# The causal mask of transposed scores: a matmul on TensorE, or a selection on GpSimd

## Chip, cores and metric

The kernel runs on the eight cores of one Trainium2 chip, each core on its own batch row of 512 tokens with 128 features. No core talks to another. The time is that of the slowest core, in microseconds (us) on the device.

## The reference, cut to what matters

Six residual layers follow each other: MLP, latent attention, MLP, FP4 MLP, attention with decay, FP4 MLP. The change is in the second, the latent attention. Per core, with 16 heads and L = 512:

```
q      = einsum('bld,dhk->blhk', x, Wq)
latent = einsum('bld,dc->blc',  x, Wkv_down)          # 32 wide
k, v   = einsum('blc,chk->blhk', latent, Wk_up / Wv_up)
attn   = einsum('bqhd,bkhd->bhqk', q, k) / sqrt(64)
attn   = softmax(where(key <= query, attn, -big))     # causal mask
y      = einsum('bhqk,bkhd->bqhd', attn, v)
x      = x + einsum('bqhd,hdo->bqo', y, Wout)
```

## The kernel before

Everything is written for five engine queues by hand. Semaphores order them; no planner or scheduler does. Both attention layers share their code; `latent` is true in layer 1, where the changed mask is.

The 16 heads form four groups of four (`NG`, `G`), a group has two pairs of heads, and a pair is worked in five **units**, so a group has ten units (0 to 9) and the layer forty. One step n of the loop over `steps(latent)` puts into the queue of TensorE first `natural(n)` and, 11 steps later (`main_lag`), `main(n - 11)`:

- `natural` (L424) makes scores with the query on the partition. VectorE (`top`, L786, reading PSUM) masks them and takes the row maxima. After the five units of a pair `split_top` (L799 a cast, L801 a subtraction, both from SBUF to SBUF, 128x8) splits them in two parts; TensorE turns these (`maxima`, L432), ScalarE copies them out (L678), and a DMA puts them under the queries, so that the second product comes out with its maximum taken off.
- `main` (L448) makes the scores again, transposed: key on the partition, query along the row, only the part on and right of the diagonal. One more matmul (L458, bf16 identity times `mask_k`) adds -1e30 above the diagonal of each 128x128 diagonal tile, one tile (128 columns) in units 0 and 1 of a pair, two tiles (256 columns) in units 2 to 4. ScalarE then takes the exponential of the 512 columns into `probs` (L699, L696) and counts `s.ex`.
- `values(g, j)` (L522, 32 columns of weights) multiplies the probabilities of group g and key tile j (order 0, 1, 3, 2) with the latent rows.
- The denominators: for groups 0 to 2 GpSimd adds the four key tiles together (`sum_tiles`: L935, L938, L941, each waiting for the one ahead of it) and TensorE sums the result over the keys (`sums_of_tiles`, L463). Group 3 goes straight to TensorE (`sums`, L463), key tile by key tile. `sums(3, 0)` stands ahead of `main(39)`, the last unit, in TensorE's queue.

`probs`, and the buffer of the sums, hold two groups. VectorE makes the inverse denominators of groups 0 and 1 (`att_inverse`, L875 to L881) while group 3 is under way; TensorE spreads them (L637) at step 46 and waits for them there. When the last sums are there, VectorE inverts again, TensorE spreads (L637) and projects (L648), and the residual is added.

In a group the first unit index that ends key tile j is given by `KEYS_DONE`; `VALUES_AFTER` is the number of steps after a group's last `main` at which its first `values` stands.

## Time and profile before

| | us |
|---|---|
| median of 3 runs | 261.69 (261.18 to 262.73) |
| the profiled execution, same measure | 261.24 |
| its span, slowest core (core 5) | 259.5 |
| its spans, all cores | 255.1 to 259.5 |
| latent layer's loop of units on core 5, first natural score to last exponential | 43.76 to 100.49 |

The profile is of one execution and one core, core 5. Times count from its first instruction. "Busy" of TensorE is modelled at a matmul's end, since matmuls overlap; the step from one start to the next is the safer reading. An instruction is written as line, output <- inputs, and xN if several equal ones are merged in one row: a matmul in f32 is two passes, and x8 is four matmuls. Lines are those of the kernel before.

### The profile page before, as it was taken

How to read it: one execution, taken by the hardware profiler on the slowest of the kernel's cores; microseconds unless marked ns; L12 is line 12 of the kernel's file. 1: busy time of each engine (PE TensorE's matmuls, PEld its weight loads, DVE VectorE, ACT ScalarE, POOL GpSimd, SP SyncE). 2: the span in 40 equal slices, each digit the busy share in tenths (PEclk: the TensorE clock that was granted, in tenths of full speed). 3: DMA queues.
4: the chain of work that ended last, by engine and by line, in shares of the span. 5: the costliest groups of instructions: out<-in, count | busy, mean ns of one | idle time of the engine just before them, and what ended most of it. 6: DMA issues, size and time to landing. Idle time of an engine off the chain costs nothing.

```text
span 259.5 us, 5102 instructions; the slowest of 8 cores (255.1 to 259.5 us)
## 1 busy us (share of the span) xinstructions
PE 220.9 (85%) x1933; PEld 166.5 (64%) x1933; DVE 183.7 (71%) x662; ACT 99.3 (38%) x193; POOL 113.2 (44%) x116
## 2 busy tenths in 40 slices
PE   7579567989989989979885789989899999997765
PEld 6369425866655657969665757656566566985654
DVE  0445892599887781537899626999988918688990
ACT  2122210328565753037221334565455464302111
POOL 2274799500739380033344204437745374033530
PEclk9859855599999999999999999999999999999997
DMA  5970049342700000030000018000000000000001
GB/s 130 224 215 10 1 68 129 47 77 51 122 6 1 4 1 3 3 38 5 1 0 0 3 39 203 3 2 5 4 3 3 4 1 3 3 0 0 3 0 40
DMA packets 8840, 9.43 MB, mean 36 GB/s; under 512 B 1872, under 2 KB 6032, under 8 KB 8784
## 3 DMA queue, kind: packets, MB, share of 16 engines
q1 hardware_dynamic: 7328, 7.80, 15.7%
q10 hardware_dynamic: 1488, 1.31, 2.1%
q8 instruction: 15, 0.25, 0.4%
q14 instruction: 9, 0.07, 0.1%
HBM read 3.74 MB, written 0.26 MB: 15 GB/s over the span
## 4 chain that ended last, share of the span: by engine, by line
DVE 47%; PE 23%; issue 19%; POOL 5%; DMA 3%; ACT 2%; SPq 0%; POOLq 0%; ACTq 0%; DVEq 0%
DVE bank L786 7%; DVE nmax L786 5%; PE bank L522 4%; DVE arena L910 3%; PE bank L448 3%; DMA x<-in_x 3%; PE bank L463 3%; DVE mm L801 3%; DVE arena L1159 3%; DVE arena L1161 2%; POOL rstd L229 2%; DVE nrm L236 2%; PE bank L648 2%; DVE mm L799 2%; DVE arena L1129 2%
## 5 line engine op out<-in xcount | busy, mean ns | idle before, releaser
L786 DVE CUSTOM_DVE_ANT_0 bank<-bank,mask_q 128x512 f32<-128x512 f32 (+3 forms) x128 | 59.6, 514 | 16.6 <-issue 16.1
L699 ACT ACTIVATE probs<-bank 128x512 f32<-128x512 f32 x64 | 37.6, 596 | 31.7 <-PE bank L458 31.1
L198 PEld LDWEIGHTS bank<-ident 128*128 128x128 f32 x326 | 45.1, 207 | 5.2 <-issue 2.1
L198 PE MATMUL bank<-ident 128*128 128x128 f32 x326 | 46.6, 291 | 1.6 <-POOL ident L1391 1.6
L910 POOL TENSOR_TENSOR arena<-probs,decay 128x384 f32<-128x384 f32 (+1 forms) x20 | 28.4, 1443 | 23.2 <-ACT probs L696 15.9
L229 POOL TENSOR_TENSOR rstd<-ve,half_neg 128x2 f32<-128x2 f32 x12 | 8.4, 701 | 47.3 <-DVE ve L222 47.3
L424 PE MATMUL bank<-kst,stack 96*128 96x512 f32 (+3 forms) x64 | 22.3, 412 | 2.9 <-DMA stack<-qpair 1.8
L935 POOL TENSOR_TENSOR arena<-probs 128x1536 f32<-128x1536 f32 x3 | 10.4, 3463 | 25.6 <-ACT probs L696 25.6
L424 PE MATMUL bank<-stack,qpair 96*128 96x512 f32 (+3 forms) x64 | 20.7, 384 | 0.9 <-DVE nmax L786 0.2
L458 PE MATMUL bank<-mask_k,ident_b 128*128 128x256 bf16 (+1 forms) x80 | 21.0, 263 | 0.0
L786 DVE DVE_READ_ACCUMULATOR2_ANT nmax<- 128x1 f32 x128 | 17.8, 139 | 0.0
L258 ACT ACTIVATE nT<-bank 128x256 f32<-128x256 f32 x12 | 4.6, 384 | 34.0 <-PE bank L252 33.9
L424 PEld LDWEIGHTS bank<-kst,stack 96*128 96x128 f32 x64 | 11.3, 207 | 9.0 <-DVE nmax L786 4.2
L1197 POOL TENSOR_TENSOR arena<-arena 128x128 f32<-128x128 f32 (+3 forms) x8 | 6.4, 794 | 23.8 <-DVE arena L1151 23.8
L448 PE MATMUL bank<-qpair,stack 100*128 100x384 f32 (+5 forms) x64 | 16.7, 329 | 0.0
L448 PE MATMUL bank<-stack,kst 98*128 98x384 f32 (+2 forms) x64 | 16.4, 324 | 0.0
L236 DVE TENSOR_SCALAR nrm<-x,mv,rstd 128x128 f32<-128x128 f32 x24 | 9.7, 446 | 8.7 <-POOL rstd L229 8.6
L910 DVE TENSOR_TENSOR arena<-probs,decay 128x384 f32<-128x384 f32 x18 | 10.8, 658 | 6.3 <-ACT probs L699 6.3
L463 PE MATMUL bank<-probs,dsel 128*32 128x128 f32 x424 | 14.8, 275 | 0.0
L424 PEld LDWEIGHTS bank<-stack,qpair 96*128 96x128 f32 x64 | 10.2, 189 | 6.7 <-DVE nmax L786 4.1
L458 PEld LDWEIGHTS bank<-mask_k,ident_b 128*128 128x128 bf16 x80 | 7.8, 97 | 8.6 <-issue 5.9
L274 PE MATMUL bank<-nT,w 128*128 128x256 f32 x32 | 10.6, 497 | 2.8 <-DMA b<-in_L_ffn_b 2.3
(159 smaller groups left out, 442.3 us busy)
## 6 DMA issues: line engine op xcount, KB each, us to landing
stack<-qpair SPq DMA_DIRECT2D x12, 256.0 KB, 4.8
decay<-in_decay SPq DMA_DIRECT2D x1, 640.0 KB
kst<-split SPq DMA_DIRECT2D x3, 192.0 KB, 3.2
qpair<-split SPq DMA_DIRECT2D x3, 192.0 KB, 3.8
probs<-in_L_attn_Wq ACTq DMA_DIRECT2D x1, 512.0 KB, 5.3
w<-in_L_ffn_W SPq DMA_DIRECT2D x2, 256.0 KB, 8.8
probs<-in_L_attn_Wout ACTq DMA_DIRECT2D x2, 256.0 KB, 10.7
x<-in_x SPq DMA_DIRECT2D x2, 128.0 KB, 6.9
```

Of the source, the lines that this page charges most:

```text
L198: pe.matmul(k.bank[bank][:, 0:P], k.ident[:, :], k.ident[:, :], start=True, stop=True)
L229: pool.tensor_tensor(k.rstd[:, half_of(a)], k.ve[:, half_of(a)], k.half_neg[:, half_of(a)], ALU.pow).then_inc(s.rstd, 1)
L236: last = dve.tensor_scalar(k.nrm[:, t, :], k.x[:, t, :], k.mv[:, t, 0:1], k.rstd[:, t:t + 1], ALU.subtract, ALU.mult)
L274: last = pe.matmul(out, k.w1[:, c * P:(c + 1) * P], k.nT[:, cols_of(a)], start=True, stop=True)
L424: last = pe.matmul(out[:, c:c + w], queries(ROWS, g, j, i * P, P), keys(ROWS, g, j, 0, w), start=True, stop=True)
L448: pe.matmul(out[:, c:c + w], keys(key_rows, g, head, j * P, P), queries(key_rows, g, head, j * P, w), start=(h, j, c) == MAIN_PIECES[u % 5 ...
L458: last = pe.matmul(diagonal, k.ident_b[:, :], mask, start=False, stop=True)
L463: return pe.matmul(k.bank[5][h * 32:(h + 1) * 32, 0:P], k.dsel[:, t * NG + g, :], src, start=first, stop=last)
L699: act.activation(k.probs[:, g % 2, head, PCOL[j]:PCOL[j] + 512], src[:, :], ACT.Exp)\
L786: last = dve.tensor_tensor_reduce(src[:, c:c + w], src[:, c:c + w], k.mask_q[:, L - w:], -1.0, -NEG, ALU.add, ALU.min, k.nmax[:, g % 2, i, ...
L910: last = eng.tensor_tensor(k.pdec[:, g % 2, h, c0:c1], k.probs[:, g % 2, h, c0:c1], k.decay[:, c0:c1], ALU.mult)
L935: pool.tensor_tensor(out, p[:, :, P:L], p[:, :, PCOL[1]:PCOL[1] + 3 * P], ALU.add)\
```

## The change

The matmul L458 is dropped in the latent layer, so `main` ends with the product itself. The mask is applied after the exponential: GpSimd sets the tile above the diagonal to zero in `probs` with `affine_select`, in place, one instruction for each key tile of a pair of heads, so 128x2x128 elements, eight to a group and 32 in the layer. Each waits for the exponentials of the units that it reads (`PAIR_KEYS_DONE`) and counts `s.mk`. `values`, `sums`, `sums_of_tiles` and `sum_tiles` wait for `s.mk` where they waited for `s.ex`. `values` stands one step later in the latent layer. The decay layer keeps its matmul.

```
-VALUES_AFTER = (2, 5)
+VALUES_AFTER = (3, 5)
...
+PAIR_KEYS_DONE = (2, 4, 5, 4)
...
-        for h, j, c in MAIN_PIECES[u % 5]:
+        pieces = MAIN_PIECES[u % 5]
+        for h, j, c in pieces:
...
-            pe.matmul(out[:, c:c + w], keys(key_rows, g, head, j * P, P),
-                      queries(key_rows, g, head, j * P, w),
-                      start=(h, j, c) == MAIN_PIECES[u % 5][0], stop=False)
+            last = pe.matmul(out[:, c:c + w], keys(key_rows, g, head, j * P, P),
+                             queries(key_rows, g, head, j * P, w),
+                             start=(h, j, c) == pieces[0], stop=latent and (h, j, c) == pieces[-1])
+        if latent:
+            last.then_inc(s.main, 1)
+            return
...
+    def keys_masked(g, j):
+
+        pe.wait_ge(s.mk, 2 * T * g + T + KEY_ORDER.index(j) + 1)
...
+    def mask_keys_after(g, pair):
+
+        for j in KEY_ORDER:
+            diagonal = k.probs[:, g % 2, 2 * pair:2 * pair + 2, PCOL[j]:PCOL[j] + P]
+            pool.wait_ge(s.ex, UNITS * g + PAIR_UNITS * pair + PAIR_KEYS_DONE[j])
+            pool.affine_select(out=diagonal, in_=diagonal, compare_op=ALU.is_ge, fill=0.0, base=0,
+                               pattern=[[0, 2], [1, P]], channel_multiplier=-1).then_inc(s.mk, 1)
...
     def sum_tiles(g):
...
-        pool.wait_ge(s.ex, UNITS * (g + 1))
+        pool.wait_ge(s.mk, 2 * T * (g + 1))
...
     if latent:
-        for g in range(NG - 1):
-            sum_tiles(g)
+        for g in range(NG):
+            for pair in range(2):
+                mask_keys_after(g, pair)
+            if g < NG - 1:
+                sum_tiles(g)
```

GpSimd's queue at the start of the latent layer, before (the row ahead of the sums belongs to the weights of a later layer):

```order
L1469 TENSOR_TENSOR arena<-arena 128x1120 [waits w4q]
L935 TENSOR_TENSOR arena<-probs 128x1536 [waits l1_ex]
L938 TENSOR_TENSOR arena<-arena,probs 128x4x256 [waits l1_ps]
L941 TENSOR_TENSOR arena<-arena,probs 128x4x128 [waits l1_ps]
L935 TENSOR_TENSOR arena<-probs 128x1536 [waits l1_ex]
```

The same place in the changed kernel (L948 is the selection; L956, L959 and L962 are the sums):

```order
L1493 TENSOR_TENSOR arena<-arena 128x1120 [waits w4q]
L948 AFFINE_SELECT probs<-probs 128x2x128 [waits l1_ex] x8
L956 TENSOR_TENSOR arena<-probs 128x1536 [waits l1_mk]
L959 TENSOR_TENSOR arena<-arena,probs 128x4x256 [waits l1_ps]
L962 TENSOR_TENSOR arena<-arena,probs 128x4x128 [waits l1_ps]
L948 AFFINE_SELECT probs<-probs 128x2x128 [waits l1_ex] x8
```

Eight selections now stand ahead of each group's sum and behind the sum of the group before; this repeats for all groups, and group 3 has the eight selections alone.

TensorE's queue at the end of the loop of units, before, from `main(38)` to the weighted values of group 3 (L522, waiting l1_mx):

```order
L448 MATMUL bank<-stack,kst 128x384 [waits l1_ex]
L448 MATMUL bank<-stack,kst 128x128
L458 MATMUL bank<-mask_k,ident_b 128x2x128
L522 MATMUL bank<-probs,latn 32x256 [waits l1_ex]
L522 MATMUL bank<-probs,latn 32x256 x3
L463 MATMUL bank<-probs,dsel 32x128 [waits l1_dsb,l1_ex]
L463 MATMUL bank<-probs,dsel 32x128 x15
L448 MATMUL bank<-stack,kst 128x256 [waits l1_ex]
L448 MATMUL bank<-stack,kst 128x256
...
L463 MATMUL bank<-arena,dsel 32x128 [waits l1_ps]
```

The same place in the changed kernel (L451 is `main`, L535 the values, L469 the sums):

```order
L451 MATMUL bank<-stack,kst 128x384 [waits l1_ex]
L451 MATMUL bank<-stack,kst 128x128
L535 MATMUL bank<-probs,latn 32x256 [waits l1_mk]
L535 MATMUL bank<-probs,latn 32x256 x3
L469 MATMUL bank<-probs,dsel 32x128 [waits l1_dsb,l1_mk]
L469 MATMUL bank<-probs,dsel 32x128 x15
L451 MATMUL bank<-stack,kst 128x256 [waits l1_ex]
L451 MATMUL bank<-stack,kst 128x256
...
L469 MATMUL bank<-arena,dsel 32x128 [waits l1_ps]
```

The mask matmul is gone from both units, and the sixteen sums ahead of the last unit now wait for the fifth of group 3's eight selections (l1_mk) instead of an exponential.

## Rows read from the trace of the kernel before

**Rows 1.** Page, part 1: busy us, share of the span, instructions, whole kernel.

```profile
PE 220.9 (85%) x1933; PEld 166.5 (64%) x1933; DVE 183.7 (71%) x662; ACT 99.3 (38%) x193; POOL 113.2 (44%) x116
```

**Rows 2.** Windows, core 5: groups 2 and 3, from sum start to next sum start or last exponential.

```profile
core 5: us, PE busy (x) PEld busy (x) DVE busy (x) ACT busy (x) POOL busy (x), PEclk, DMA share, GB/s
77.64:89.11 11.47, 11.47 (x125) 7.04 (x117) 8.63 (x45) 7.16 (x14) 7.14 (x3) 1.00 0.01 3
89.11:100.49 11.38, 10.52 (x138) 6.55 (x134) 6.99 (x6) 6.40 (x13) 7.10 (x3) 1.00 0.01 2
```

**Rows 3.** Timeline of GpSimd (start, duration, instruction): the sums of groups 0 to 2.

```profile
66.29 3.47 POOL L935 TENSOR_TENSOR arena<-probs 128x1536 f32<-128x1536 f32 x1 [17.37 <-ACT probs L696]
69.83 2.36 POOL L938 TENSOR_TENSOR arena<-arena,probs 128x1024 f32<-128x1024 f32 x1
72.28 1.29 POOL L941 TENSOR_TENSOR arena<-arena,probs 128x512 f32<-128x512 f32 x1
...
89.11 3.46 POOL L935 TENSOR_TENSOR arena<-probs 128x1536 f32<-128x1536 f32 x1 [4.18 <-ACT probs L696]
92.65 2.37 POOL L938 TENSOR_TENSOR arena<-arena,probs 128x1024 f32<-128x1024 f32 x1
95.09 1.27 POOL L941 TENSOR_TENSOR arena<-arena,probs 128x512 f32<-128x512 f32 x1
```

**Rows 4.** Timeline of ScalarE: exponentials of units 7 to 9 (group 0), 8 and 9 (group 2).

```profile
64.07 1.20 ACT L699 ACTIVATE probs<-bank 128x512 f32<-128x512 f32 x2 [0.56 <-PE bank L458]
65.61 0.60 ACT L696 ACTIVATE probs<-bank 128x512 f32<-128x512 f32 x1 [0.35 <-PE bank L458]
...
87.95 0.60 ACT L699 ACTIVATE probs<-bank 128x512 f32<-128x512 f32 x1 [0.77 <-PE bank L458]
88.44 0.59 ACT L696 ACTIVATE probs<-bank 128x512 f32<-128x512 f32 x1
```

**Rows 5.** Groups of instructions, TensorE, from 44 to 112 us: the mask matmul.

```profile
L458 PE MATMUL bank<-mask_k,ident_b 128*128 128x256 bf16 (+1 forms) x40 | 10.5, 263 | 0.0
```

**Rows 6.** Timeline of TensorE: the maxima of pair 4, and two units of group 2.

```profile
72.58 0.60 PE L432 MATMUL bank<-ident,mm 128*4 128x128 f32 x4 [0.66 <-DVE mm L801]
...
87.39 0.40 PE L448 MATMUL bank<-stack,kst 98*128 98x384 f32 x2
87.63 0.28 PE L458 MATMUL bank<-mask_k,ident_b 128*128 128x256 bf16 x1
87.67 0.48 PE L448 MATMUL bank<-stack,kst 98*128 98x256 f32 x2
87.99 0.28 PE L458 MATMUL bank<-mask_k,ident_b 128*128 128x256 bf16 x1
```

**Rows 7.** Timeline of TensorE: sums(3, 0), the mask of the last unit, what follows.

```profile
98.22 1.08 PE L463 MATMUL bank<-probs,dsel 128*32 128x128 f32 x32
...
99.57 0.28 PE L458 MATMUL bank<-mask_k,ident_b 128*128 128x256 bf16 x1
99.79 0.43 PE L463 MATMUL bank<-probs,dsel 128*32 128x128 f32 x8
```

**Rows 8.** Groups by form, GpSimd: line, shape, count, busy us, mean ns of one.

```profile
L1459 POOL TENSOR_SCALAR_AFFINE_SELECT pat<-pat 8x2048 f32<-8x2048 f32 x2 | 4.1, 2062 | 0.3
...
L1432 POOL TENSOR_SCALAR_AFFINE_SELECT dsel<-dsel 128x256 f32<-128x256 f32 x2 | 1.0, 511 | 0.0
...
L1391 POOL TENSOR_SCALAR_AFFINE_SELECT ident<-ident 128x128 f32<-128x128 f32 x1 | 0.3, 292 | 0.2 <-POOL ident L1389 0.2
```

**Rows 9.** Timeline of VectorE: small SBUF-to-SBUF instructions while GpSimd runs, and not.

```profile
70.48 1.74 DVE L799 CAST mm<-nmax 128x8 fp32r<-128x8 f32 x1
72.26 0.17 DVE L801 TENSOR_TENSOR mm<-nmax,mm 128x8 f32<-128x8 f32 x1
...
76.92 0.17 DVE L799 CAST mm<-nmax 128x8 fp32r<-128x8 f32 x1
...
82.88 0.71 DVE L799 CAST mm<-nmax 128x8 fp32r<-128x8 f32 x1
...
92.70 2.47 DVE L881 SCALAR_TENSOR_TENSOR rparts<-rhigh,minus_low,rden 128x128 fp32r<-128x128 f32 x1
```

More of the change, by code:

```diff
@@ L125, in __init__ @@
             self.ps = sem(f"l{i}_ps")
+            self.mk = sem(f"l{i}_mk")
             self.ln = sem(f"l{i}_ln")
@@ L464, in row_sum @@
                          start=first, stop=last)
+    def keys_masked(g, j):
+        pe.wait_ge(s.mk, 2 * T * g + T + KEY_ORDER.index(j) + 1)
     def sums(g, j):
-        pe.wait_ge(s.ex, UNITS * g + KEYS_DONE[j])
+        if latent:
+            keys_masked(g, j)
+        else:
+            pe.wait_ge(s.ex, UNITS * g + KEYS_DONE[j])
         if g >= SET and j == KEY_ORDER[0]:
@@ L481, in sums_of_tiles @@
     def sums_of_tiles(g):
-        pe.wait_ge(s.ex, UNITS * (g + 1))
+        keys_masked(g, KEY_ORDER[-1])
         for h in range(G):
@@ L507, in values @@
         if latent:
-            pe.wait_ge(s.ex, UNITS * g + KEYS_DONE[j])
+            keys_masked(g, j)
         for h in range(G):
```

## The prediction

> **What bounds the kernel now.** Over the whole span TensorE is busy 85%, VectorE 71%, GpSimd 44% [rows 1], but the change touches one stage only, so I read that stage. Cut at the starts of GpSimd's sums [rows 2], groups 2 and 3 take 11.47 and 11.38 us. In the first of them TensorE is busy all of it and VectorE 8.63: TensorE is what sets the pace there, at full granted clock (1.00, its 2.4 GHz level). GpSimd works 7.1 us of each group, in one block: 66.29 to 72.28 + 1.29 = 73.57, so 7.28 us, and then idles some 4.1 us until the group's last exponential is there [rows 3]. That idle time is what the change wants to use. The third thing to see is how GpSimd and VectorE meet. An 8-element cast that takes 0.17 us at 76.92, with GpSimd idle, takes 1.74 from 70.48, ending 0.03 after GpSimd's L938 (69.83 + 2.36 = 72.19), and 0.71 from 82.88; the last instruction of the inverse takes 2.47 us from 92.70 and ends at 95.17, just behind L938 (92.65 + 2.37 = 95.02) [rows 3, 9]. TensorE waited 0.66 us for the first of them [rows 6].
>
> **What is removed.** Forty mask matmuls, 10.5 us of modelled busy time, 263 ns each [rows 5]. They overlap their neighbours, so the steps count: L448 to L458 is 0.24 us as without it, L458 to the next L448 0.04, and that next product takes 0.32 to its own L458 instead of 0.24 [rows 6]. So a mask costs 0.04 + 0.08 = 0.12 us ahead of a product, and 0.22 ahead of sums (99.57 to 99.79, rows 7). Forty at 0.12 are 4.8 us; the other end, 40 x 0.263, is 10.5. For ten units I take 1.2 us of TensorE's 11.47. If TensorE stayed the bound, the kernel would win at least 30 units' worth, 3.6 us. It does not stay the bound.
>
> **What is added.** Thirty-two selections on GpSimd, 2 x 128 elements each. Their price m from the rows on the same instruction [rows 8]: 0.292 us for one run of 128 elements, 0.511 for 256 in sixteen runs of 16, 2.062 for 2048 in four runs of 512. Between the two shapes with long runs the slope is 1.77 us / 1920 = 0.92 ns an element, so 256 elements in two runs take 0.292 + 0.118 = 0.41 us, of which the next hides some 0.01: **m = 0.40 us**. The upper bound is 0.51 from the same element count plus the 0.07 to 0.08 us that stand between two dependent sums (66.29 + 3.47 to 69.83), 0.59; the lower is 0.38. Below 0.292 there is no reason to go. It is nearest to the long-run rows, so 0.40.
>
> GpSimd's work for a group becomes 7.28 + 8 x 0.40 + 0.07 = 10.55 us, against TensorE's 11.47 - 1.2 = 10.3. The two are level, and GpSimd's queue is strictly in order, so what counts is when each sum can start.
>
> **A sum starts later.** Before, it began 0.08 us after the exponential of unit 9. Now selections for key tiles 1 and 3 need unit 8, the last one unit 9, and they run one behind the other. In group 2 unit 8's exponential ends at 88.55 and unit 9's at 89.03 [rows 4]: three selections from 88.63 end at 89.83, plus 0.07 gives 89.90 where 89.11 stood, **+0.79 us** minus what TensorE has gained by then. In group 0 the two ends are 65.27 and 66.21, so the last selection starts at 66.29 and the sum at 66.76, +0.47.
>
> **What TensorE has gained by then.** Here the port conflict takes most back. With sum 0 0.47 us late, less the 0.12 us of unit 9's mask, L938 runs from about 70.2 to 72.5, and the cast of pair 4, ready at about 70.3, ends at 72.55 instead of 72.22. TensorE stands at `maxima` for it and resumes 0.33 us late; all that it saved ahead of that point is lost. To the end of group 1 four more masks are gone, 0.48: net gain 0.15. The same happens at pair 6: ready at about 82.1, with sum 1 started at about 78.2 its L938 runs 81.7 to 84.1, so the subtraction ends at 84.35 and `maxima` starts at some 84.45, 0.3 us later than before; four more masks make it a net gain of 0.2. So sum 2 starts at 89.11 + 0.79 - 0.2 = 89.7, +0.6.
>
> **The end.** Sum 2 takes 7.25 us (89.11 to 96.36, rows 3) and ends at 96.95. Only then come group 3's selections. `sums(3, 0)` needs the fifth: 96.95 + 0.05 + 5 x 0.40 = 99.0, plus a hop of 0.08: 99.1 instead of 98.22 [rows 7], **+0.87**. It stands ahead of `main(39)`, so the last unit, its exponential, and all that follows are queued behind it. One mask matmul less behind it, 0.22, leaves **+0.65 us**. The last selection (exponential end + 0.5 us) is hidden by the group 2 sums, the values and the other sums that stand ahead of its own readers, none of which needs it. TensorE would be there itself earlier: the inverse waits for L938 of sum 2 as before, so it ends at some 95.7 instead of 95.17 [rows 9], and the 3.05 us from there to 98.22, less three masks (0.36), bring it to 98.4. That leaves 0.7 us of cover; the one-step delay of `values` lies under it too.
>
> The profiled execution took 261.24 us, so 261.9 on its scale; the median of the runs is 0.45 higher, and I forecast on that scale: 261.69 + 0.65 = **262.3 us**. Half a percent, 1.3 us, is about what a measurement of this kernel can tell from no change. So "no change that can be told" is the forecast, on the slow side, and the 4.8 us that TensorE is relieved of go into GpSimd's queue.
>
> **Rivals.**
> *GpSimd's queue runs without gaps (fast).* If VectorE's casts fall between GpSimd's instructions, TensorE keeps its gain and only GpSimd's work sets the end: sum 0 from 66.7 to 73.98, 3.27 for selections, sum 1 77.25 to 84.53, sum 2 87.8 to 95.05, fifth selection 97.1, TensorE 97.2: -1.02 - 0.22 = -1.25, so 260.4. For it: VectorE has 2.8 us of slack in group 2 [rows 2]. Against: the casts come 3 to 5 us behind a sum's start, which is where L935 and L938 run. It is also the floor: even so the gain hardly passes half a percent. Chance 0.17.
>
> *The selection is dearer (slow).* At 0.51 the sum 2 start is 89.03 - 0.48 + 0.08 + 1.53 + 0.07 - 0.2 = 90.03, its end 97.3, the fifth selection 99.85, TensorE 99.95: +1.73 - 0.22 = +1.5, 263.2. At 0.59 it is 264. It decides from m = 0.49. Chance 0.15.
>
> *The port conflict costs more than it gives back (slow).* At 72.26 the subtraction began 0.02 us before GpSimd's L941 and went through in 0.17; at 92.70 an instruction began 0.05 after L938 (92.65) and was held 2.47 us [rows 3, 9]. If the subtractions of pairs 4 and 6 lose this race, each is held for L941, 1.29 us. Then the group ends 1.3 us later, sum 2 starts at 91.0, TensorE comes to `sums(3, 0)` at 100.4: +2.2 - 0.22 = +2.0, 263.7. The point is a gap of 0.09 us between GpSimd instructions. Chance 0.15. The Trainium skill (GPSIMD Engine Reference, Key points) has GpSimd share its SBUF interfaces with VectorE, in contention with VectorE instructions in a two-port mode or with two SBUF inputs. By that rule the maxima, which read PSUM, go free, and the casts and subtractions pay, so it speaks against giving GpSimd more to do here; the trace agrees, with the cast's 1.74 us.
>
> *The clock.* TensorE will idle a microsecond or so near 98 us. Group 3 already holds 11.38 - 10.52 = 0.86 us of idle time with the granted clock at 1.00 [rows 2]. A fall to the lower level would double the 7 us of matmuls behind. Chance 0.03.
>
> **How the numbers follow.** The forecast case has 0.50 (261.2 to 262.9). Of the fast rival and of the forecast's lower edge 0.13 lie more than 1.3 us below 261.69. The slow ones, their sizes spread around 263.2 to 264, give 0.30 above 263.0. Faster 0.13, same 0.57, slower 0.30. The range runs from 260.3, the floor, to 264.1, the dearer selection at its bound: it leaves out the clock and a selection cheaper than 0.38 in a gapless queue.
>
> **What the profile would show.** Forecast: selections of about 0.41 us; GpSimd busy over 90% from 66 us to 99 us; the fifth selection of group 3 ending near 99; an idle TensorE of about 1 us ahead of the sixteen sums in front of the last unit, released by GpSimd; casts that end with L938's successor. Wrong if TensorE reaches these sums after the fifth selection, which makes VectorE or TensorE the bound; if the selections take 0.5 or more; or if the last exponential ends more than 1 us from 101.1.

## The result and the profile after

The changed kernel takes 266.04 us (median of 4 runs, 263.02 to 266.72) against 261.88 for the kernel before on the same chip (4 runs, 261.18 to 262.73): ratio 1.0154, 95% interval 1.0101 to 1.0206. It is slower, by some 4 us, and the forecast was 262.3, in a range of 260.3 to 264.1.

First the page of the kernel after, part 1, beside rows 1. TensorE has its 40 matmuls less and yet is busy 4.6 us longer; GpSimd has 32 selections and 12.1 us more.

```profile
PE 225.5 (85%) x1893; PEld 170.4 (64%) x1893; DVE 184.5 (70%) x662; ACT 98.9 (37%) x193; POOL 125.3 (47%) x148
...
L948 POOL TENSOR_SCALAR_AFFINE_SELECT probs<-probs 128x256 f32<-128x256 f32 x32 | 12.2, 406 | 21.0 <-ACT probs L712 16.8
```

The second row is a group of part 5: a selection takes 0.406 us, and 0.36 from start to start in a row of five (1.84 us, below). The price of 0.40 was close. Timeline of GpSimd, core 0 of the kernel after (start, duration, line), groups 1 to 3:

```profile
75.54 3.47 POOL L956 TENSOR_TENSOR arena<-probs 128x1536 f32<-128x1536 f32 x1
...
82.78 1.83 POOL L948 TENSOR_SCALAR_AFFINE_SELECT probs<-probs 128x256 f32<-128x256 f32 x5
85.45 0.77 POOL L948 TENSOR_SCALAR_AFFINE_SELECT probs<-probs 128x256 f32<-128x256 f32 x2 [0.84 <-ACT probs L712]
86.46 0.41 POOL L948 TENSOR_SCALAR_AFFINE_SELECT probs<-probs 128x256 f32<-128x256 f32 x1 [0.24 <-ACT probs L709]
86.95 3.46 POOL L956 TENSOR_TENSOR arena<-probs 128x1536 f32<-128x1536 f32 x1
...
92.92 1.28 POOL L962 TENSOR_TENSOR arena<-arena,probs 128x512 f32<-128x512 f32 x1
94.15 1.84 POOL L948 TENSOR_SCALAR_AFFINE_SELECT probs<-probs 128x256 f32<-128x256 f32 x5
```

A group takes 86.95 - 75.54 = 11.41 us against 11.47 [rows 2]: next to nothing is gained from ten masks less. Timeline of VectorE, core 6, the same instructions as rows 9:

```profile
69.00 1.92 DVE L812 CAST mm<-nmax 128x8 fp32r<-128x8 f32 x1
70.95 0.17 DVE L814 TENSOR_TENSOR mm<-nmax,mm 128x8 f32<-128x8 f32 x1
...
81.29 1.26 DVE L812 CAST mm<-nmax 128x8 fp32r<-128x8 f32 x1
...
91.60 2.46 DVE L894 SCALAR_TENSOR_TENSOR rparts<-rhigh,minus_low,rden 128x128 fp32r<-128x128 f32 x1
```

The cast that starts at 69.00 ends at 70.92, just behind GpSimd's middle sum (68.52 to 70.88 there), and the subtraction gets through in 0.17: the forecast's picture. So where is the time? Group 3, from the start of the last sum of tiles to the last exponential, on core 0 and on core 6 (windows, columns as in rows 2):

```profile
core 0: us, PE busy (x) PEld busy (x) DVE busy (x) ACT busy (x) POOL busy (x), PEclk, DMA share, GB/s
...
86.95:98.19 11.24, 9.47 (x119) 5.63 (x120) 7.22 (x6) 6.45 (x13) 9.65 (x10) 1.00 0.01 2
```

```profile
core 6: us, PE busy (x) PEld busy (x) DVE busy (x) ACT busy (x) POOL busy (x), PEclk, DMA share, GB/s
...
88.02:101.68 13.66, 11.90 (x108) 7.08 (x110) 7.22 (x6) 6.48 (x13) 9.64 (x10) 0.76 0.01 2
```

The same instructions, with the same VectorE time (7.22) and 2.4 us between them, because core 6 was granted 0.76 of the clock. Timelines of TensorE there, core 0, then core 6:

```profile
93.14 1.08 PE L650 MATMUL bank<-rparts,bsel 128*128 128x128 f32 x8 [1.23 <-DVE rparts L894]
...
95.62 0.64 PE L535 MATMUL bank<-probs,latn 128*32 128x256 f32 x8
96.07 1.06 PE L469 MATMUL bank<-probs,dsel 128*32 128x128 f32 x32
97.06 0.51 PE L451 MATMUL bank<-stack,kst 98*128 98x256 f32 x2
```

```profile
94.21 1.08 PE L650 MATMUL bank<-rparts,bsel 128*128 128x128 f32 x8 [1.22 <-DVE rparts L894]
...
97.55 1.08 PE L535 MATMUL bank<-probs,latn 128*32 128x256 f32 x8
98.40 1.93 PE L469 MATMUL bank<-probs,dsel 128*32 128x128 f32 x32
100.26 0.80 PE L451 MATMUL bank<-stack,kst 98*128 98x256 f32 x2
```

Both wait 1.2 us for the inverse, which TensorE now reaches early. Then core 0 goes on at 2.4 GHz and core 6 at 1.2 from 95.2 to 102.0, where `sums(3, 0)` takes 1.93 us for 1.06. I call such a stretch a fall. In the kernel before no core shows one between 52 and 140 us; in the kernel after cores 3 and 5 do from 64 to 71, and cores 3 to 6 between 93 and 102.

A measured time is that of the slowest core, so I also cut every core's span into five stages and take the mean over the eight cores of the profiled execution: the start (to the first row maxima of the latent layer), the latent layer, the MLP and FP4 layers (to the first row maxima of layer 4), the decay layer, the last FP4 layer. The kernels below "after" are described further down.

In brackets the time at the lower clock. "Long" is whether SyncE has an issue over 1.0 us, where others take 0.6, among those that copy the split halves of layer 4's rows (`split`) into `kst` and `qpair`; it has one on all 8 cores or on none. The last column is not of the profiled execution: it is the mean span over a kernel's executions (their number in brackets), less that of the kernel before on the same chip. Medians, ratios and this column are of fast executions only, and as pad's profiled one is slow (268.1 us), its row of stages is not to be set against the others; I read pad on its undisturbed cores.

| kernel | median us | ratio to before, 95% | start | latent | MLP, FP4 | decay | last | all | long | all executions |
|---|---|---|---|---|---|---|---|---|---|---|
| before | 261.88 | | 42.2 (13.9) | 63.6 (7.0) | 50.4 (1.3) | 67.8 (0.0) | 32.9 (1.3) | 256.9 | no | |
| after | 266.04 | 1.010 to 1.021 | 42.3 (17.5) | 65.8 (11.5) | 51.8 (3.4) | 68.3 (1.7) | 33.7 (8.4) | 261.9 | yes | +3.1 to +3.6 (4) |
| delay1 | 264.29 | 1.004 to 1.022 | 41.6 (14.6) | 64.4 (6.7) | 50.3 (3.8) | 67.8 (0.0) | 32.6 (1.7) | 256.7 | no | +1.3 (3) |
| delay2 | 265.85 | 1.012 to 1.024 | 41.9 (15.4) | 65.4 (7.2) | 53.6 (9.8) | 67.8 (0.4) | 33.2 (2.1) | 261.9 | no | +4.3 (4) |
| none | 263.42 | 1.005 to 1.010 | 41.5 (15.2) | 63.5 (10.8) | 51.8 (2.1) | 68.4 (2.1) | 33.5 (6.9) | 258.7 | yes | +2.1 (9) |
| both | 264.54 | 1.006 to 1.019 | 42.0 (16.6) | 66.7 (9.4) | 50.4 (1.3) | 67.8 (0.4) | 33.5 (3.8) | 260.3 | no | +3.5 (4) |
| warm | 267.42 | 1.021 to 1.028 | 42.5 (17.9) | 65.9 (9.4) | 52.3 (3.4) | 69.0 (5.1) | 33.6 (6.7) | 263.2 | yes | +5.5 (4) |
| late | 268.92 | 1.026 to 1.036 | 41.6 (15.4) | 66.7 (14.5) | 51.8 (3.4) | 68.4 (3.0) | 33.4 (5.2) | 262.0 | yes | +5.6 (4) |
| hybrid | 265.85 | 1.012 to 1.023 | 42.1 (13.6) | 65.4 (10.2) | 51.8 (2.6) | 68.3 (1.3) | 33.5 (5.7) | 261.1 | yes | +3.3 (4) |
| none_warm | 262.68 | 1.003 to 1.011 | 41.6 (16.6) | 62.3 (8.6) | 52.3 (3.4) | 68.0 (2.6) | 32.6 (1.6) | 256.8 | yes | +1.2 (10) |
| pad | 264.91 | 1.005 to 1.020 | 42.1 (9.4) | 65.3 (10.7) | 50.6 (3.8) | 67.7 (0.0) | 32.6 (2.0) | 258.4 | no | +2.1 (3) |
| fill | 263.22 | 1.004 to 1.012 | 42.0 (17.4) | 64.2 (6.9) | 51.0 (3.0) | 68.6 (3.0) | 33.4 (5.2) | 259.2 | yes | +2.0 (9) |
| fewer | 264.72 | 1.004 to 1.018 | 42.9 (12.4) | 63.8 (7.7) | 52.1 (2.6) | 69.0 (5.1) | 33.7 (7.6) | 261.5 | yes | +3.2 (4) |
| shift | 263.43 | 1.005 to 1.010 | 41.9 (14.2) | 63.5 (6.7) | 50.9 (2.6) | 69.4 (0.0) | 33.2 (7.6) | 258.9 | no | +1.9 (10) |
| all | 262.02 | 1.000 to 1.006 | 42.0 (13.8) | 64.5 (7.5) | 50.5 (1.7) | 67.7 (0.0) | 32.9 (2.4) | 257.6 | no | -0.1 (12) |
| before_pad | 261.06 | 0.998 to 1.005 | 42.4 (9.4) | 63.7 (7.3) | 51.2 (3.4) | 67.8 (0.0) | 32.5 (0.0) | 257.5 | no | -0.3 (12) |

The ratios are to the runs of the kernel before on the same chip (medians 260.94 to 261.88). In the profiled execution the mean span grew by 5.0 us: 2.2 in the latent layer, the only one that the change touches, 2.7 in later layers, whose code is the same, and 0.1 in the start. That execution is the slowest of four: their mean spans are 261.9, 258.8, 261.0 and 260.3, where the kernel before has 256.9 in its profiled execution and means of 256.9 to 257.4 on four other chips. So the typical growth is 3.1 to 3.6 us, and the stages above say where one execution lost its time, not how much each costs on average.

### The profile page after: what moved, and what is told of

Read it like the earlier page. It is cut to its first block, busy times and chain, and to the rows that moved or that the text cites. A ratio compares the mean times of both kernels' runs of the same rounds, so it can differ in the third digit from the quotient of the medians.

```text
span 264.8 us, 5054 instructions; the slowest of 8 cores (257.3 to 264.8 us)
## 1 busy us (share of the span) xinstructions
PE 225.5 (85%) x1893; PEld 170.4 (64%) x1893; DVE 184.5 (70%) x662; ACT 98.9 (37%) x193; POOL 125.3 (47%) x148
## 4 chain that ended last, share of the span: by engine, by line
DVE 48%; PE 20%; issue 20%; POOL 5%; DMA 3%; ACT 2%; SPq 0%; POOLq 0%; ACTq 0%; DVEq 0%
DVE bank L799 7%; DVE nmax L799 5%; DMA x<-in_x 3%; PE bank L535 3%; DVE arena L923 3%; DVE mm L814 3%; DVE mm L812 3%; PE bank L469 3%; DVE arena L1183 3%; PE bank L451 2%; DVE arena L1185 2%; PE bank L1121 2%; POOL rstd L230 2%; DVE nrm L237 2%; PE bank L661 2%
## 5 line engine op out<-in xcount | busy, mean ns | idle before, releaser
L799 DVE CUSTOM_DVE_ANT_0 bank<-bank,mask_q 128x512 f32<-128x512 f32 (+3 forms) x128 | 59.5, 514 | 16.8 <-issue 16.6
L199 PEld LDWEIGHTS bank<-ident 128*128 128x128 f32 x326 | 47.4, 216 | 5.1 <-issue 2.1
L199 PE MATMUL bank<-ident 128*128 128x128 f32 x326 | 48.8, 300 | 1.6 <-POOL ident L1415 1.6
L712 ACT ACTIVATE probs<-bank 128x512 f32<-128x512 f32 x64 | 37.4, 595 | 33.5 <-PE bank L464 17.3
L948 POOL TENSOR_SCALAR_AFFINE_SELECT probs<-probs 128x256 f32<-128x256 f32 x32 | 12.2, 406 | 21.0 <-ACT probs L712 16.8
L426 PEld LDWEIGHTS bank<-kst,stack 96*128 96x128 f32 x64 | 11.5, 212 | 11.4 <-DVE nmax L799 7.3
L451 PE MATMUL bank<-stack,kst 98*128 98x384 f32 (+2 forms) x64 | 17.6, 343 | 0.1
L451 PE MATMUL bank<-qpair,stack 100*128 100x384 f32 (+5 forms) x64 | 16.7, 329 | 0.0
L469 PE MATMUL bank<-probs,dsel 128*32 128x128 f32 x424 | 15.9, 289 | 0.0
L923 DVE TENSOR_TENSOR arena<-probs,decay 128x384 f32<-128x384 f32 x18 | 10.8, 657 | 6.3 <-ACT probs L712 6.3
L426 PEld LDWEIGHTS bank<-stack,qpair 96*128 96x128 f32 x64 | 10.2, 189 | 7.6 <-DVE nmax L799 4.1
L451 PEld LDWEIGHTS bank<-stack,kst 98*128 98x128 f32 x64 | 11.7, 202 | 3.7 <-ACT probs L712 1.9
L1098 PE MATMUL bank<-wgu,nT 128*128 128x352 f32 x32 | 12.2, 533 | 1.9 <-ACT nT L259 1.9
L469 PEld LDWEIGHTS bank<-probs,dsel 128*32 128x32 f32 x424 | 11.8, 115 | 2.9 <-issue 1.3
## 6 DMA issues: line engine op xcount, KB each, us to landing
probs<-in_L_attn_Wout ACTq DMA_DIRECT2D x2, 256.0 KB, 10.2
```

The costliest lines, as they stand in the source:

```text
L199: pe.matmul(k.bank[bank][:, 0:P], k.ident[:, :], k.ident[:, :], start=True, stop=True)
L426: last = pe.matmul(out[:, c:c + w], queries(ROWS, g, j, i * P, P), keys(ROWS, g, j, 0, w), start=True, stop=True)
L451: last = pe.matmul(out[:, c:c + w], keys(key_rows, g, head, j * P, P), queries(key_rows, g, head, j * P, w), start=(h, j, c) == pieces[0], ...
L469: return pe.matmul(k.bank[5][h * 32:(h + 1) * 32, 0:P], k.dsel[:, t * NG + g, :], src, start=first, stop=last)
L712: act.activation(k.probs[:, g % 2, head, PCOL[j]:PCOL[j] + 512], src[:, :], ACT.Exp)\
L799: last = dve.tensor_tensor_reduce(src[:, c:c + w], src[:, c:c + w], k.mask_q[:, L - w:], -1.0, -NEG, ALU.add, ALU.min, k.nmax[:, g % 2, i, ...
```

## The experiments

### First: a delay, the mask left out, both masks

**delay1, delay2** are the kernel before with one and two unused reciprocals on VectorE ahead of the latent layer's residual.

```diff
     dve.wait_ge(s.out, a + 1)
+    if s.layer == 1 and a == 0:
+        for i in range(2):
+            dve.reciprocal(k.split[:, i, 0:P].bitcast(F32), k.den_sb[:, :])
```

> The kernel before, plus one VectorE reciprocal (128x128, about 0.95 us; its result is not used) on the path at the end of the latent layer, behind the wait for the projection; nothing else changes. In the changed kernel the latent layer ends about 0.9 us later than before on core 0, and the granted clock of the later layers, whose code is the same, fell to its lower level in places where it had not (core 0: from 137.1, 171.3, 239.5 and 253.2 us). Theory 1, position: a mere shift of the later layers of this size brings those falls. Then this kernel takes 2.5 to 4 us more than before, 264.5 to 266, with a mean clock of all cores under 0.94. Theory 2, the falls come from what the latent layer itself now does (TensorE idle, fewer matmuls, GpSimd busier): then this kernel takes 1.0 us more, 262.9, and its clock stays at about 0.955.

> The kernel before plus two such reciprocals, 1.95 us. Theory 1 (position): not simply twice the first; the falls depend on where the later layers' idle stretches of TensorE lie, so time is 263.8 plus anything from 0 to 3 us, and need not be above that of the kernel with one reciprocal. Theory 2: 263.8, the clock as before.

Measured: ratios 1.0130 and 1.0181, with intervals over a percent wide, so the mean spans say more: -0.2 and +5.0 us in the profiled executions. The latent layer grew by 0.8 and 1.8, as put in. With delay2 the next stage has 51.3 to 55.0 us on single cores, with 3.4 to 13.7 us at the lower clock, where before has 49.9 to 51.2. So 1.8 us of delay bring another 3 behind it, at no change of code (4.3 in all over the four executions). With 0.8 it depends on the execution: the mean spans are 256.6, 258.6 and 260.9 us, against 257.4 before, so the profiled one, which lost nothing, is the best of three. Neither kernel has a long issue.

**none** is the kernel before without the mask matmul, and no mask at all in its place.

```diff
-            pe.matmul(out[:, c:c + w], keys(key_rows, g, head, j * P, P),
+            last = pe.matmul(out[:, c:c + w], keys(key_rows, g, head, j * P, P),
...
+        if latent:
+            last.then_inc(s.main, 1)
+            return
```

> The kernel before with the latent layer's causal mask of the transposed scores left out altogether (no matmul, no selection; this part of the computation is missing). The most that relieving TensorE of forty mask matmuls can give. By my sum, 0.12 us a mask with the pace set by TensorE, the latent layer ends 2 to 4 us earlier on a core at full clock, if VectorE's casts that wait for GpSimd do not take it back; if they do, under 1 us. Whether the whole kernel gains that much depends on the clock of the later layers (theory 1) or not (theory 2).

It is slower than before (1.0075) with less work. The clock falls on all 8 cores between 90 and 98 us, behind a wait of 1.5 us for the inverse, and so the latent layer is only 0.15 us shorter. No selection is in it: taking the matmuls out is enough for the fall, and for 2.6 us in the later layers (51.8, 68.4 and 33.5 for 50.4, 67.8 and 32.9).

**both** is the kernel after with the mask matmul kept (the same lines taken out again).

> The changed kernel with the mask matmul kept too: both masks, so GpSimd has its selections and TensorE keeps all its work. If GpSimd's queue sets the end of the latent layer, as I hold, this takes within 0.4 us of the changed kernel's latent layer (sums of groups 1 and 2 at the same times within 0.3 us, end of the layer +0.2 us). If TensorE's lighter work did gain something, the latent layer ends 1 us or more later than in the changed kernel.

At full clock (cores 0, 2 and 6, whose lower stretch is the start's) the latent layer takes 65.95 to 65.99 us against 63.65 before: the selections and what waits for them cost 2.3 us. The kernel after has 64.0 to 64.2 on its four cores without a fall, so in it the 40 matmuls give back 1.9, against my expectation that GpSimd's queue alone sets the end. The MLP and FP4 stage has 50.4 us here, with all 32 selections: the 51.8 after is not theirs.

But the other five cores (1, 3, 4, 5, 7) fall between 95 and 101 us, for 3.4 us each, and have 67.0 to 67.3 us. No matmul is missing here, so the selections too are enough for a fall. The wait ahead of the spread is 0.87 us, no longer than before (0.86); what is new are shorter waits ahead of it. Those over 0.3 us between 55 and 97 us add up on core 0 to 1.5 us before, 2.3 in both and 3.2 after. On core 1 of both, which fell at 97.1:

```profile
90.84 1.06 PE L532 MATMUL bank<-probs,latn 128*32 128x512 f32 x8 [0.32 <-ACT yT L748]
...
94.99 1.08 PE L647 MATMUL bank<-rparts,bsel 128*128 128x128 f32 x8 [0.87 <-DVE rparts L891]
```

### Second: TensorE's idle time, and the fifth selection

**warm** is the kernel after with unused matmuls where TensorE waits: 6 ahead of the spread, 4 ahead of `sums(3, 0)`. **none_warm** is none with 7 ahead of the spread (again with no mask).

```diff
         if n == ALL_UNITS + lag - 2:
+            if latent:
+                warm(pe, k, 0, 4)
             sums(NG - 1, KEY_ORDER[0])
...
+            if latent:
+                warm(pe, k, 0, 6)
             for a in HALVES:
                 att_spread(pe, k, s, 0, a)
```

> The changed kernel with TensorE given unused matmuls (128x128, into a free bank) where it would wait: six ahead of the spread of the inverse (it idled 1.2 us there), four ahead of the sixteen sums in front of the last unit. In the changed kernel the latent layer took 64.0 to 64.2 us on four cores and 67.5 on the four whose granted clock fell to the lower level near 93 to 102 us. Theory A: the fall comes from TensorE's idle time there. Then no core shows a fall between 90 and 105 us and all eight take 64.1 to 64.6 us for the layer; the mean over cores drops by 1.5. Rival B: it comes from something else (GpSimd's load, the chip): then about half the cores still show 67.5. Either way the later layers keep falls by their position, so the kernel's time is 263 to 266.

> The latent layer with no mask at all on the transposed scores (that part of the computation is missing), plus seven unused matmuls ahead of the spread of the inverse. Without them all eight cores fell to the lower clock at 91 to 97 us, where TensorE idled 1.5 us, and the layer took 63.0 to 64.0 us, no less than before. Theory A: with the idle time filled no core falls there and the layer takes 61.3 to 62.2 us, which is what forty mask matmuls are really worth. Rival B: falls remain, 63.5 us and more.

No fall between 90 and 105 us on any core, in either. none_warm's latent layer is 62.25 us, 62.0 to 62.2 on the five cores without another fall. That is what the masks are worth by themselves, 63.64 - 62.25 = 1.4 us; without the filling it was 0.15. In warm the 10 matmuls stand in TensorE's way and cost 1.2 us (65.3 for 64.1 without a fall), three cores still fall at 62 to 71, and later stages are longer: as a remedy it fails, at ratio 1.0241. The falls at 90 to 105 us follow TensorE's idle time in the whole set of kernels: 23 of 40 cores have one where the mask matmuls are gone or the selections are in and nothing fills the wait (after, none, both, late, hybrid), none of 32 where it is filled (warm, none_warm, fill, all), and none of 48 where mask and idle time are as before (before, delay1, delay2, fewer, shift, before_pad).

**late** moves `sums(3, 0)` behind the last unit of scores, so that nothing ahead of the last exponential waits for the fifth selection.

```diff
-        if n == ALL_UNITS + lag - 2:
+        if n == ALL_UNITS + lag - 2 and not latent:
             sums(NG - 1, KEY_ORDER[0])
...
     if latent:
         values(NG - 1, KEY_ORDER[0])
+        sums(NG - 1, KEY_ORDER[0])
```

> The changed kernel with the sixteen sums that need the fifth selection of group 3 put behind the last unit and the values instead of ahead of them. My prediction held that this wait sets the end of the layer (+0.87 us). If so, the layer ends 0.6 to 0.9 us earlier on a core without a clock fall, 63.3 us. Rival: TensorE has that work to do in any order and came to it just when the selection was done (core 0 shows no idle time there), so the layer takes the same 64.0 within 0.3 us.

Without a fall the latent layer has 64.10 to 64.25 us (cores 1, 2 and 5), as after. Nothing is gained, so the fifth selection doesn't set the end. Four cores fall for longer (69.1 us), and with a ratio of 1.0308 it is the slowest of all.

**hybrid** masks groups 0 to 2 by selection and group 3 by matmul (SELECTED is 3).

```diff
+        selected = latent and g < SELECTED
...
-        if latent:
+        if selected:
             last.then_inc(s.main, 1)
             return
...
-            for pair in range(2):
+            for pair in range(2 if g < SELECTED else 0):
```

> Selection on GpSimd for groups 0 to 2, the mask matmul kept for group 3, where nothing hides GpSimd's queue. Six of the ten mask matmuls come ahead of the spread, where TensorE idled 1.2 us, four behind it: 0.5 to 0.9 us more work at the end, so 64.6 to 64.9 us for the layer on a core without a fall. If idle time makes the clock fall (theory A), no core falls near 93 to 102 us and the mean over cores is 1 us below the changed kernel's 65.8; if not, half the cores fall as before.

Four cores have 64.1 to 64.9 us, one has 62.8, and three with a fall have 66.4 to 68.0. Two of them fall at 97 to 102 us, behind a wait of 0.87 us ahead of the spread, where I had expected no fall. Both the cost and the falls are there with three groups.

### Third: two suspects by themselves

A record is one pass of a matmul in the trace. Between the latent layer's end and layer 4 the kernels with 20 to 40 matmul records less have 50.7 to 51.4 us even on cores that show no lower clock there; the others 49.9 to 50.1. Followed instruction by instruction on two such cores, before and after agree to 0.06 us until one issue on SyncE. Timelines of SyncE, before (core 3) and after (core 5), both at full clock in this stage:

```profile
149.82 0.58 SPq L1010 DMA_DIRECT2D kst<-split  x1
150.44 0.57 SPq L1013 DMA_DIRECT2D kst<-split  x1
151.05 1.19 SPq L1010 DMA_DIRECT2D qpair<-split  x2
152.29 0.57 SPq L1013 DMA_DIRECT2D qpair<-split  x1
```

```profile
154.49 1.17 SPq L1034 DMA_DIRECT2D kst<-split  x2
155.70 0.57 SPq L1037 DMA_DIRECT2D kst<-split  x1
156.31 2.07 SPq L1034 DMA_DIRECT2D qpair<-split  x2
158.43 0.58 SPq L1037 DMA_DIRECT2D qpair<-split  x1
```

Two issues take 2.07 us instead of 1.19 (one of them 1.46 instead of 0.6), the halves land later, and VectorE idles 5.43 us ahead of layer 4's first maxima, not 4.10:

```profile
154.88 0.69 DVE L786 CUSTOM_DVE_ANT_0 bank<-bank,mask_q 128x512 f32<-128x512 f32 x1 [4.10 <-issue]
```

```profile
161.47 0.69 DVE L799 CUSTOM_DVE_ANT_0 bank<-bank,mask_q 128x512 f32<-128x512 f32 x1 [5.43 <-issue]
```

What else is under way shows in the DMA queues of exactly the stretch 156.31 to 158.38 of core 5: a block of instructions. Before, the same block comes between 142 and 146 us, with no other transfer beside it:

```profile
q1 hardware_dynamic: 138, 0.19, 36.6%
q8 instruction: 1, 0.02, 4.2%
```

```profile
q8 instruction: 1, 0.02, 1.8%
```

This load (16,384 bytes) comes in both kernels when TensorE has started about as many matmul records: 959 on core 0 before, 39.1 us after the latent layer's end, and 956 on core 5 after, 46.4 us after it (949 to 981 on every core of the sixteen kernels). Forty records less, and the load stands at a later place of the program, among SyncE's issues.

The Trainium skill (Runtime: NRT & Kernel Launch, Instruction fetch mechanics) has an engine's instructions fetched in blocks of 16 KiB over a DMA queue of its sequencer, with a cost that is "mostly hidden". The block's size agrees with the trace; hidden it is for TensorE, whose records start as before, but not for SyncE's two issues of 2.07 us. Over the sixteen kernels each of the 64 long issues has such a load starting within 0.4 us of its own start, and of the 688 issues `qpair<-split` with no load beside them none takes over 0.61. It holds for these issues alone: `qpair<-mrow`, `stack<-mrow` and `stack<-qpair` meet loads of this queue some 380 times, later than 25 us into the span, and take at most 0.66.

Two runs test the place, one from each side. **pad** is the kernel after with 40 more records in idle places ahead of the latent layer, **fewer** the kernel before with 34 less.

```diff
-WARM = dict(start=10, half=4,
+WARM = dict(start=18, half=11,
...
         latent_rows()
+        warm(pe, k, 3, 5)
```

```diff
-WARM = dict(start=10, half=4,
-            norm=12, natural=1, relu=8, rows=(14, 3))
+WARM = dict(start=0, half=0,
+            norm=12, natural=1, relu=8, rows=(14, 0))
```

> The kernel after, with 20 more unused float32 matmuls (40 matmul records, as many as the mask matmuls that the change took out) in idle places of TensorE ahead of the latent layer. Nothing of the computation is left out. In the kernel after, TensorE's 16 KB block of instructions loads (queue q8) at the moment at which SyncE issues the split halves of layer 4: one of these issues took 1.1 to 1.7 us where it took 0.59 before, and the stage from the latent layer's end to layer 4 had 51.3 us on a core that showed no lower clock, against 49.9 to 50.0 before. Theory 'the program got 40 records shorter, so the block's load falls 8 us later and meets the split's DMAs': with the count restored the load is back at 38 to 39 us after the latent layer's end, no such issue is over 0.7 us, the stage has 49.9 to 50.1 us on cores without a lower clock there, and the time is about 1.0 to 1.4 us under that of the kernel after, 264.6 to 265.2. Rival 'the stage is longer for lack of TensorE's clock': it stays at 51.3 or more on such cores, and the time stays at 266.

> The kernel before, its mask untouched, without 17 unused float32 matmuls (34 records) that it issues ahead of the latent layer's scores to keep TensorE busy. Nothing of the computation is left out. Theory 'the load of TensorE's block of instructions moves with the count of records': the load that stood at 38 to 39 us after the latent layer's end stands at about 45 to 46, one of SyncE's issues of split halves takes over 1.0 us, and the stage from the latent layer's end to layer 4 has 51.0 to 51.5 us on cores without a lower clock there, against 49.9 to 50.0, though nothing in that stage or in the mask was changed. The start may cost up to 2 us at a lower clock. Rival 'the longer stage belongs to the selections or to a clock that fell earlier': it stays at 49.9 to 50.0 on such cores.

pad: the load is back at 38.4 to 39.2 us on all 8 cores, no issue behind it is over 0.72, and the stage has 49.95 to 50.05 us on cores 0, 2, 4, 5 and 6, the decay layer 67.6 to 67.8 and their last layer 32.4 to 32.5. These five cores span 254.5 to 256.5 us, no more than before. The other three fell in the latent layer (67.2 to 67.6 us). The median is 264.91 us, inside what I had expected, but of three times from 263.74 to 266.22, so the time itself proves little; the stage does. fewer: the load stands at 46.5 to 48.9, one issue takes 1.22 to 1.83 us on all 8 cores, and the stage has 51.05 to 51.4 on the cores at full clock (0, 4 and 6). SyncE in fewer, core 3:

```profile
154.16 0.57 SPq L1013 DMA_DIRECT2D kst<-split  x1
154.77 2.31 SPq L1010 DMA_DIRECT2D qpair<-split  x2
157.13 0.57 SPq L1013 DMA_DIRECT2D qpair<-split  x1
```

The mask is untouched in fewer, and its mean span is 261.5 us, the kernel after's 261.9 (260.5 for both over their four executions): 1.7 us more than before in the MLP and FP4 stage, 1.2 in the decay layer, 0.8 in the last. Another 0.7 us are in the start, where the unused matmuls were taken out, so fewer also comes later to all that follows.

**fill** is the kernel after with an unused matmul where the mask stood in the first ten units, and 4 ahead of the spread.

```diff
         if latent:
             last.then_inc(s.main, 1)
+            if n < 10:
+                pe.matmul(k.bank[5][:, 0:P], k.ident_b[:, :], k.mask_k[:, :], start=True, stop=True)
             return
...
+            if latent:
+                warm(pe, k, 0, 4)
             for a in HALVES:
                 att_spread(pe, k, s, 0, a)
```

> The kernel after, with one unused bfloat16 matmul where the mask matmul stood for the first 10 of the 40 units (the stretch in which VectorE sets the pace), and 4 unused float32 matmuls (8 records) right ahead of the spread that waits for GpSimd's selections. Nothing of the computation is left out. Theory 'TensorE's new idle time brings the lower clock': no stretch at the lower clock at 62 to 71 us, nor at 90 to 105 us, on any core; the latent layer (from its first maxima to its residual) has 64.0 to 64.6 us on all 8 cores where the kernel after had 67.5 on four. The 18 records also put TensorE's block of instructions about 4 us earlier, so the long issue of the split's DMA should go as well, and the next stage has 50.0 to 50.5. Time then 262.0 to 263.5. Rival 'the clock falls by chance or by the later layers': falls in the latent layer remain on some cores and the time is 265 or more.

No fall from 52 to 130 us on any core, and the latent layer has 64.13 to 64.34 us on all 8: this part as expected. TensorE's wait at 60 to 62 us, ahead of where two cores fell at 64 after, is 0.4 us here and not 0.6. The long issue stayed, which I had expected to go. The load came at 46.0 to 46.5 us, again among the issues, with 971 to 975 records started, where before it had 949 to 959: the count alone does not fix its moment. TensorE starts only four records between 42 and 45 us after the latent layer's end, and the load fell behind that stretch; why it did not come ahead of it isn't shown.

**shift** is the kernel before with the two reciprocals of delay2 ahead of layer 4's residual instead (`s.layer == 4`).

> The kernel before, with two unused reciprocals of 128x128 (together about 2 us) on VectorE ahead of the residual of layer 4, the decay layer. Nothing of the computation is left out. Theory 'the last layer's time depends on where it falls against the moments at which the level of TensorE's clock changes': the last layer, whose code is the same, goes from 32.4 to 33.65 us (0 to 3.4 us of them at the lower clock) to 33.6 to 33.75 with up to 9 us at the lower clock, as in the kernel after, so that 2 us of delay cost 2.5 to 3.2. Rival 'the last layer lost its clock to the selections': it stays at a mean of 32.9 and the time rises by 1.9 to 2.1.

The decay layer grew by 1.65 us. The last layer, windows from its first instruction behind that residual to the end, core 3 before and in shift:

```profile
222.64:255.07 32.43, 23.09 (x166) 19.70 (x164) 25.15 (x84) 4.59 (x14) 10.60 (x14) 1.00 0.03 9
```

```profile
226.33:260.04 33.71, 24.64 (x151) 20.15 (x149) 25.12 (x85) 4.59 (x14) 10.61 (x14) 0.86 0.03 8
```

Four cores go to 33.7 us with 9.2 to 9.3 at the lower clock, as after, two to 33.2 with 8.1, and two stay at 32.4 (one of them with 7.1 at the lower clock). The mean is 33.2, less than expected, for 32.9 before, where three cores already have 33.65. The mean span grew by 2.0 (1.9 over ten executions): coming later costs this layer up to 1.3 us on a core, but some 0.3 in the mean.

### Fourth: do the parts add up

**all** is fill with 22 more unused records in idle places at the start, so that the count is that of before. **before_pad** is pad's edit on the kernel before, a control.

```diff
-WARM = dict(start=10, half=4,
+WARM = dict(start=18, half=7,
```

> The kernel after with both remedies: the unused matmuls of the run that filled TensorE's idle time (one in place of the mask in the first 10 units, 8 records ahead of the spread), and 22 more unused records in idle places ahead of the latent layer, so that TensorE has as many records as in the kernel before. Nothing of the computation is left out. Theory 'two costs beside the selections: TensorE's idle time (lower clock in the latent layer) and the block of instructions that meets the split's DMAs': no core shows a lower clock at 62 to 71 or 90 to 105 us, the latent layer has 64.0 to 64.4 us on all 8, no issue of a split's DMA is over 0.7 us, the next stage 50.0 to 50.6, the decay layer 67.6 to 67.9, and the mean span over the cores is 256.0 to 257.5 against 256.9 before: time 260.5 to 262.5, no measurable difference from before, with 1.0 us at most left for the selections themselves. Rival 'the two don't add up, something else of the change costs 2 us or more': the mean span stays at 258.5 or more and the time at 263 or more.

> The kernel before, with the 40 unused records in idle places ahead of the latent layer that the run with restored count had. Nothing of the computation is left out. A control for the unused matmuls themselves. Theory 'they act on the kernel after by the place of the instruction load': here they move that load from 38.5 to about 30 us after the latent layer's end, where SyncE issues nothing, so the stages stay at 63.6, 50.0 to 50.4 and 67.8 us and the time within 0.5% of before. Rival 'they help by themselves, by TensorE's clock in the start': the time falls by 1 us or more, and what they gained in the kernel after was not the load's.

all: 262.02 us, ratio 1.0033 (1.0003 to 1.0063). No core falls in the latent layer, which has 64.3 to 64.6 us; the load is at 38.4 to 39.1; no issue is long; the later stages are those of before to 0.05 us in the mean. Of 5.0 us of mean span 0.7 are left, 0.8 in the latent layer and -0.1 elsewhere; over all twelve executions the mean span is 257.3, that of before 257.4. TensorE on core 6 of all, where core 6 after waited 1.22 us:

```profile
91.66 1.05 PE L199 MATMUL bank<-ident 128*128 128x128 f32 x8
92.96 1.11 PE L654 MATMUL bank<-rparts,bsel 128*128 128x128 f32 x8 [0.24 <-DVE rparts L898]
```

before_pad: 1.0016 (0.9983 to 1.0049), no difference that can be told; the mean span over twelve executions is 0.3 us under that of before, so up to 0.3 of what all regained may be the unused matmuls' own. All 8 cores now have 3.4 us at the lower clock in the MLP and FP4 stage and none in the last layer: 51.2 and 32.5 for 50.4 and 32.9.

## Why the prediction was wrong

The forecast of the latent layer's own balance came true in size, in part by luck, and the sum around it left out the clock and what the rest of the kernel does. Two steps failed: the clock's chance of 0.03, and the unspoken term of nothing for all that lies behind the latent layer.

- **The selection's price**, 0.40: close (0.406 by itself, 0.36 from start to start in a row).
- **Casts take TensorE's gain back**: right in kind (the 1.92 us cast). The masks' worth was mis-sized as long as it was put at "at least 30 units' worth, 3.6 us" for a TensorE that stays the bound: none_warm gives 1.4 us, both against after 1.9.
- **A sum starts later**: forecast +0.47, +0.79 less gains, +0.6 for sum 2. Core 0 has +0.79, +1.05 and +0.98 against core 0 before (63.92 for 63.13, 75.54 for 74.49, 86.95 for 85.97). Core 0 comes to the layer 0.50 us later than in the run before (41.85 for 41.35), so the selections' own share is +0.29, +0.55 and +0.48: the second and third are near the forecast.
- **The end**: "`sums(3, 0)` needs the fifth", an idle TensorE of 1 us there, is false. On core 0 the fifth ends at 95.99 and TensorE starts the sums at 96.07 behind its own work, with no idle time in front. These 0.08 us are just the hop that I had counted, so the trace alone leaves open which of the two came last; late removed the dependence and gained nothing. The total for the layer, +0.65, is near the +0.45 measured at full clock (64.1 for 63.65) and the +0.8 of all, but by the balance of 2.3 us of selections and waits against 1.9 of matmuls, not by this wait: that the size agrees is luck.
- **The clock, "Chance 0.03"**: the step that failed. I took 0.86 us of idle time at a granted clock of 1.00 [rows 2] as a sign of safety. After the change the same stretch holds 11.24 - 9.47 = 1.77, and four of eight cores fell, which cost 3.4 us on each (67.5 for 64.1), 1.7 in the mean. That TensorE idles was foreseen, at the wrong place: it is at the spread, 1.2 us, and in shorter waits ahead of it.
- **Nothing else moves**: assumed without a word, by adding the latent layer's +0.65 to the whole time. Forty records less moved a load of instructions onto SyncE's issues: 1.3 us on a core at full clock. In fewer, with the mask as before, the decay layer comes to 69.0 and the last to 33.7 us; after has 68.3 and 33.7, before 67.8 and 32.9.

The account of the mean span in the profiled execution, +5.0 (3.1 to 3.6 over four): selections less matmuls 0.5, the clock in the latent layer 1.7, the MLP and FP4 stage 1.4, decay layer 0.5, last layer 0.8, start 0.1. How the later stages' 2.7 divides between the long issue and the falls that follow it isn't settled: all and fewer show that it comes and goes with the load's place, while delay2, with no long issue, shows that lateness alone can bring 3.5.

Open: why four cores fall and four don't with the same instructions and the same wait; and why a load of instructions for TensorE makes this issue on SyncE longer and not the others that it meets. That they coincide is shown on 8 of 8 cores in each of eight kernels, and no such issue is in the other eight.

## What to carry to other kernels

Relieving an engine is not free where nothing else gets faster: the work taken from TensorE became idle time, and idle time cost it its clock on some cores. New waits for another engine do the same, as both shows. Ask of every removed matmul whether TensorE then waits, and for whom. Count the records that a change adds or removes, and see where the instruction loads stand before and after; here one that met the DMA issues of the split, which are on the path, cost over a microsecond layers away from the edit. And cut every core's span into stages before explaining the slowest core's time, since in the profiled execution over half of the loss was in code that nobody touched. Then compare that execution with the others: the same kernel's mean span differs by 3 us among four, and one profile can be the best or the worst of them.

## What the runs showed of the hardware that I had not expected

- One block of TensorE's instructions, 16,384 bytes on q8, beside SyncE's issue `qpair<-split`: that issue takes 1.1 to 2.1 us, not 0.59. Other issues that meet such a block are no longer than without (`stack<-mrow` 0.65). Its place moves with the number of matmul records ahead, in both directions (40 added, 34 and 40 removed), but 18 added did not bring it back.
- The clock falls on single cores of eight that run the same instructions, and filling a wait of 1.2 to 1.5 us with 8 to 14 unused records removed the falls at 90 to 102 us on all of them.
- Time at the lower clock costs by what waits for TensorE there: 3.4 us of it in the MLP and FP4 stage cost 1.2 at 142.5 to 146 us (before, core 1: the stage has 51.16) and nothing at 137.5 to 141 (delay1, core 0: 49.94). In the last layer 9.3 us of it cost 1.3, and 7.1 on core 1 of shift nothing (32.41).
- On GpSimd a selection of 2 x 128 elements on 128 partitions takes 0.406 us, and five in a row 1.84, 0.36 from one start to the next.
